# V scales sent with the V codes, the first four groups in a new order, and the up weights ahead of the last O codes

### Which function is being tuned?

```python
def _dequant(codes, scales):                      # GS = 128
    return (codes.astype(float32) - 8.0) * repeat(scales, GS, axis=0)

def attn(h):                                      # NH 32, NKV 8, HD 128
    q = rope((h @ _dequant(q_codes, q_scales)))   # codes 512 x 4096
    k = rope((h @ _dequant(k_codes, k_scales)))   # codes 512 x 1024, each key head for 4 query heads
    v =       h @ _dequant(v_codes, v_scales)     # codes 512 x 1024
    p = softmax(q @ k.T * HD**-0.5 + causal)
    return (p @ v) @ _dequant(o_codes, o_scales)  # codes 4096 x 512

x = x + attn(layernorm(x))
h = layernorm(x)
x = x + (silu(h @ W_gate.T) * (h @ W_up.T)) @ W_down.T   # M = 1792, float16 weights
```

### What does the change do?

V's scales are repeated over the partitions in HBM and packed with V's codes, so that one load of 512 KB per group brings both; the `spread` products, their ScalarE copies and the loads of the scale rows fall away. The first four groups (0 to 3) are written out in an order of their own on every engine, with other PSUM banks for some units (`q_bank`, `v_bank`, `FIRST_OUT_BANK`); from group 4 on the loop is as before. The loads of the first groups are in a new order, three small ones are issued by ScalarE, group 0 is normalised by GpSimd instead of VectorE, half of the first Q cast moves from GpSimd to ScalarE, and up's load is issued ahead of the O codes of the last two groups.

```diff
-VECTOR_NORMALISED = [0, LAST - 1, LAST]
+VECTOR_NORMALISED = [LAST - 1, LAST]
...
+HEAD = 3
 K_BANK = [0, 1]
 Q_BANK = [3, 4, 3, 2]
 V_BANK = 2
-OUT_BANK = [2, 0, 1, 4]
+FIRST_OUT_BANK, OUT_BANK = [0, 1, 2, 4], [2, 0, 1, 4]
...
-        v_codes = ring("v_codes", CODES, [P, KT * P], I32)
-        v_scale = sb("v_scale", [P, GROUPS, KT * P], F32)
...
+        v_codes = ring("v_codes", CODES, [P, 2, KT * P], I32)
...
+        def q_bank(g, h):
+            return ps_pv if h == 2 and g < HEAD else ps_u[Q_BANK[h]]
+        def v_bank(g):
+            return ps_s[0] if g == 0 else ps_u[V_BANK]
...
+                    sp.dma_start(v_codes[n][:].rearrange("p s c -> p (s c)"), vc[g][:, 0:2 * KT * P]).then_inc(d_v[n], 16)
...
-                sp.dma_start(ident[:], eye).then_inc(d_id, 16)
-                sp.dma_start(v_scale_rows, vs).then_inc(d_vs_rows, 16)
-                sp.dma_start(v_scale_all[:], vs_all).then_inc(d_vs, 16)
-                sp.dma_start(unit_scale[:], us).then_inc(d_us, 16)
                 load_k(0)
                 load_q(0, 0)
                 load_q(0, 1)
-                load_v(0)
+                load_k(1)
                 sp.dma_start(rope_tk[:, 0], rope_k).then_inc(d_tab_k, 16)
                 sp.dma_start(rope_tq[:, 0], rope_q).then_inc(d_tab_q, 16)
-                load_k(1)
-                sp.dma_start(out_scale[:], os_).then_inc(d_os, 16)
                 load_q(1, 0)
                 load_q(1, 1)
+                load_v(0)
                 load_k(2)
+                load_q(2, 0)
+                load_q(2, 1)
+                load_v(1)
                 sp.dma_start(mask[:], causal).then_inc(d_mask, 16)
-                for i in range(GROUPS):
-                    if active(i + 1):
-                        load_v(i + 1)
-                    if i and active(i + 2):
-                        load_k(i + 2)
-                    if active(i + 2):
-                        load_q(i + 2, 0)
-                        load_q(i + 2, 1)
-                    if i == LAST - 1:
-                        load_down(0)
-                    if i:
-                        load_o(i - 1)
-                load_o(LAST)
+                load_v(2)
+                for i in range(HEAD, GROUPS):
+                    load_k(i)
+                    if i == HEAD:
+                        sp.dma_start(out_scale[:], os_).then_inc(d_os, 16)
+                    load_q(i, 0)
+                    load_q(i, 1)
+                    load_v(i)
+                    load_o(i - HEAD)
+                load_down(0)
+                load_o(LAST - 2)
                 load_down(1)
                 sp.wait_ge(ln_row, TILES)
                 sp.dma_start(x_res, x_own).then_inc(d_own, 16)
-                sp.wait_ge(q_cast, of_pair(GROUPS - 1, PAIRS - 1))
+                sp.dma_start(up_16[:], wu).then_inc(d_up, 16)
+                load_o(LAST - 1)
+                load_o(LAST)
+                sp.wait_ge(q_cast, of_q_cast(GROUPS - 1, PAIRS - 1))
                 sp.dma_start(gate_16, wg).then_inc(d_gate, 16)
-                sp.dma_start(up_16[:], wu).then_inc(d_up, 16)
...
+                act.dma_start(ident[:], eye).then_inc(d_id, 16)
+                act.dma_start(v_scale_all[:], vs_all).then_inc(d_vs, 16)
+                act.dma_start(unit_scale[:], us).then_inc(d_us, 16)
...
-                spread_to_sbuf(0)
-                spread_to_sbuf(1)
+                cast_q(0, 1)
                 first_k(0)
-                spread_to_sbuf(2)
-                for i in range(GROUPS):
+                for h in range(HPG):
+                    first_q(0, h)
+                turn_tables()
+                first_k(1)
+                cast_q(1, 0)
+                cast_q(1, 1)
+                first_q(1, 0)
+                first_q(1, 1)
+                v_to_sbuf(0)
+                first_q(1, 2)
+                first_q(1, 3)
+                first_k(2)
+                cast_q(2, 0)
+                cast_q(2, 1)
+                v_to_sbuf(1)
+                first_q(2, 0)
+                first_q(2, 1)
...
-                    dve.wait_ge(spread_out, g + 1)
                     if g >= RING:
                         dve.wait_ge(v_mm, g - RING + 1)
-                    product(wv[g % RING][:].rearrange("p k d -> p (k d)"), v_codes[n][:], v_scale[:, g, :]).then_inc(wv_prod, 1)
+                    product(wv[g % RING][:].rearrange("p k d -> p (k d)"), v_codes[n][:, 0], f(v_codes[n][:, 1])).then_inc(wv_prod, 1)
...
+                largest_v_scale_inverse()
+                terms_k(0)
+                other_terms_q(0, 0)
+                other_terms_q(0, 1)
+                terms_k(1)
+                v_weights(0)
+                other_terms_q(1, 0)
+                other_terms_q(1, 1)
+                v_weights(1)
+                terms_k(2)
+                maxima(0, 0)
+                maxima(0, 1)
+                other_terms_q(2, 0)
+                inverse_sums(0)
+                other_terms_q(2, 1)
+                v_weights(2)
+                maxima(1, 0)
+                maxima(1, 1)
+                terms_k(3)
+                other_terms_q(3, 0)
+                output_scales()
...
+                cast_first_q()
+                cast_k(1)
                 pool.wait_ge(tab_turned, 4)
-                for i in range(GROUPS):
+                rope_even_keys(0)
+                rope_even_queries(0)
+                rope_odd_keys(0)
+                rope_odd_queries(0)
+                cast_k(2)
+                rope_even_queries(1)
+                rope_odd_queries(1)
+                rope_even_keys(1)
+                cast_k(3)
+                normalise_probs(0)
+                rope_even_queries(2)
+                rope_odd_queries(2)
+                normalise_probs(1)
+                rope_odd_keys(1)
+                cast_k(4)
+                rope_even_queries(3)
+                rope_odd_queries(3)
...
-                def spread(g):
-                    if g == 0:
-                        pe.wait_ge(d_vs_rows, 16)
-                        pe.wait_ge(ln_32, TILES)
-                    if g >= 3:
-                        pe.wait_ge(spread_out, g - 1 if g > 4 else g - 2)
-                    pe.matmul(spread_banks[g][:], ident[0:GROUPS, g:g + 1].broadcast_to([GROUPS, P]), v_scale_rows,
...
-                spread(0)
-                spread(1)
-                spread(2)
-                for i in range(GROUPS):
+                for h in range(HPG):
+                    q_unit(0, h)
+                k_unit(1, 0)
+                k_unit(1, 1)
+                pe.wait_ge(ln_32, TILES)
+                keep_clock_up(ps_s[1], CLOCK_FIRST)
+                q_unit(1, 0)
+                q_unit(1, 1)
+                v_unit(0)
+                q_unit(1, 2)
+                q_unit(1, 3)
+                keep_clock_up(ps_s[1], CLOCK_FIRST)
+                k_unit(2, 0)
+                k_unit(2, 1)
+                scores(0)
+                v_unit(1)
+                for h in range(HPG):
+                    q_unit(2, h)
+                scores(1)
+                k_unit(3, 0)
+                k_unit(3, 1)
+                q_unit(3, 0)
+                q_unit(3, 1)
+                v_unit(2)
+                transposes(0, 0)
+                transposes(0, 1)
+                values(0)
+                q_unit(3, 2)
+                q_unit(3, 3)
+                transposes(1, 0)
+                transposes(1, 1)
+                output(0, 0)
+                output(0, 1)
+                output(0, 2)
+                output(0, 3)
+                values(1)
+                scores(2)
+                k_unit(4, 0)
+                k_unit(4, 1)
+                v_unit(3)
...
+        "vc": np.stack([a["v_codes"].reshape(KT, P, NKV, P).transpose(2, 1, 0, 3).reshape(NKV, P, -1), np.broadcast_to(
+            a["v_scales"].view(np.int32).reshape(KT, NKV, P).transpose(1, 0, 2).reshape(NKV, 1, -1), (NKV, P, KT * P))], 2),
```

More of the change, by code:

```diff
@@ L201, in layer_kernel @@
         ln_32, ln_hi, ln_lo = sem("ln_32"), sem("ln_hi"), sem("ln_lo")
-        k_cast, q_cast, wv_prod, o_cast, o_cast_last, o_cast_v, down_cast, down_cast_act = (
-            sem(n) for n in ("k_cast", "q_cast", "wv_prod", "o_cast", "o_cast_last", "o_cast_v", "down_cast", "down_cast_act"))
+        k_cast, q_first, q_cast, wv_prod, o_cast, o_cast_last, o_cast_v, down_cast, down_cast_act = (
+            sem(n) for n in ("k_cast", "q_first", "q_cast", "wv_prod", "o_cast", "o_cast_last", "o_cast_v", "down_cast", "down_cast_act"))
         m_chain, m_ones, m_mm = sem("m_chain"), sem("m_ones"), sem("m_mm")
@@ L243, in of_pair, with of_q_cast @@
             return 2 * g + j + 1
+        def q_bank(g, h):
+            return ps_pv if h == 2 and g < HEAD else ps_u[Q_BANK[h]]
+        def v_bank(g):
+            return ps_s[0] if g == 0 else ps_u[V_BANK]
+        def of_q_cast(g, j):
+            return 2 * g + j
         def of_block(g, j, b):
@@ L254, in out_bank @@
                 return ps_pv
```

(209 more changed lines are left out.)

38 lines of the change are left out of this document (12 added, 26 removed).

### What did one profiled run look like?

One profiled execution on the slowest core, in us unless ns is written; L12 is line 12 of the kernel. 1 busy time (PEld: TensorE's weight loads), 2 busy tenths in 40 slices (PEclk: granted clock), 3 DMA queues, 4 the chain that ended last, 5 costly groups with the idle time before them and its releaser, 6 DMA issues.

```text
span 149.8 us, 3752 instructions; the slowest of 8 cores (144.4 to 149.8 us)
## 1 busy us (share of the span) xinstructions
PE 136.3 (91%) x1314; PEld 113.0 (75%) x1314; DVE 105.3 (70%) x358; ACT 101.9 (68%) x251; POOL 83.1 (55%) x96
## 2 busy tenths in 40 slices
PE   5959999999969989999999799999959997999991
PEld 4544445777948978898898698898748895999981
DVE  0850360858994999999999999998976965332332
ACT  3461526737958979999999879979398895423330
POOL 3015004896643679599599699599946606900000
PEclk9985555589999999999999999999999999999999
DMA  4899999999991019929949770070799991000002
GB/s 138 132 236 334 297 300 289 314 322 323 312 325 63 0 22 274 353 84 278 365 133 255 282 275 13 0 269 18 243 214 321 299 416 54 4 0 4 0 0 70
DMA packets 8817, 28.59 MB, mean 191 GB/s; under 512 B 1112, under 2 KB 2008, under 8 KB 7520
## 3 DMA queue, kind: packets, MB, share of 16 engines
q1 hardware_dynamic: 8800, 28.36, 60.5%
HBM read 28.10 MB, written 0.26 MB: 189 GB/s over the span
## 4 chain that ended last, share of the span: by engine, by line
PE 34%; POOL 19%; DMA 15%; issue 12%; DVE 9%; ACT 6%; SPq 3%; DVEq 0%; POOLq 0%; ACTq 0%
DMA up<-wu 12%; PE ps_u L1178 9%; PE ps_s L1077 6%; PE ps_u L961 4%; POOL roped L849 3%; POOL turn L845 3%; POOL prob L856 3%; POOL roped L837 3%; PE ps_pv L1209 2%; PE ps_u L938 2%; DMA x_all<-x 2%; PE ps_u L973 2%; PE ps_s L1209 2%; PE ps_u L1055 2%; SPq L315 2%
## 5 line engine op out<-in xcount | busy, mean ns | idle before, releaser
L679 DVE SCALAR_TENSOR_TENSOR raw<-ps_u,unit_scale,raw 128x128 f32<-128x128 f32 x96 | 27.0, 342 | 8.5 <-ACT raw L410 7.7
L620 DVE SCALAR_TENSOR_TENSOR out_t<-ps_u,out_scale_m,out_t 128x128 f32<-128x128 f32 x84 | 22.9, 340 | 0.9 <-PE ps_u L1055 0.9
L961 PE MATMUL ps_u<-xn_lo,wq 128*128 128x128 f16 x128 | 18.2, 231 | 0.0
L961 PE MATMUL ps_u<-xn_hi,wq 128*128 128x128 f16 x128 | 18.1, 231 | 0.0
L973 PE MATMUL ps_u<-wv,xn 128*128 128x128 f32 x128 | 17.1, 290 | 0.0
L1055 PE MATMUL ps_u<-heads_hi,wo 128*128 128x128 f16 x124 | 16.1, 219 | 1.0 <-ACT v_sb L366 0.9
L973 PEld LDWEIGHTS ps_u<-wv,xn 128*128 128x128 f32 x128 | 16.1, 205 | 0.7 <-issue 0.6
L668 DVE SCALAR_TENSOR_TENSOR raw_k<-ps_u,unit_scale,raw_k 128x256 f32<-128x256 f32 x24 | 11.5, 480 | 6.7 <-ACT raw_k L404 6.1
L1055 PE MATMUL ps_u<-heads_lo,wo 128*128 128x128 f16 x124 | 16.1, 219 | 0.0
L961 PEld LDWEIGHTS ps_u<-xn_hi,wq 128*128 128x128 f16 x128 | 13.2, 104 | 3.8 <-issue 3.8
L425 ACT ACTIVATE prob<-prob,least 128x128 f32<-128x128 f32 (+1 forms) x32 | 14.2, 445 | 0.7
(11 more groups left out here) (142 smaller groups left out, 347.1 us busy)
## 6 DMA issues: line engine op xcount, KB each, us to landing
q_codes<-qc SPq DMA_DIRECT2D x16, 512.0 KB, 9.9
o_codes<-oc SPq DMA_DIRECT2D x8, 1024.0 KB, 7.3
k_codes<-kc SPq DMA_DIRECT2D x8, 256.0 KB, 9.1
v_codes<-vc SPq DMA_DIRECT2D x8, 256.0 KB, 9.0
down<-wd SPq DMA_DIRECT2D x7, 256.0 KB, 7.9
q_codes<-wg SPq DMA_DIRECT2D x1, 1792.0 KB, 13.7
up<-wu SPq DMA_DIRECT2D x1, 1792.0 KB, 18.6
x_all<-x SPq DMA_DIRECT2D x2, 256.0 KB, 3.1
```

The lines of the kernel that those rows point to most:

```text
L620: dve.scalar_tensor_tensor(out=out_t[:, c, :], in0=out_bank(g, h)[:, kcols(c)], scalar=out_scale_m[:, c, HPG * g + h:HPG * g + h + 1], in1 ...
L679: dve.scalar_tensor_tensor(out=row, in0=halves_of(ps_u[Q_BANK[h]][:, kcols(k)]), scalar=unit_scale[:, g, 1 + h, k:k + 1], in1=row, op0=ALU ...
L961: mm = pe.matmul(halves_of(ps_u[Q_BANK[h]][:, kcols(k)]), wq[g % RING][:, h, k, :], halves_of(part[:, k, :])[:, :, 0:EARLY], start=part is ...
```

### How long did it take before?

| what | value |
|---|---|
| time, median of 3 runs (range) | 152.51 us (152.47 to 152.65) |
| the profiled execution: its time, the span of its slowest core | 151.83 us, 149.8 us |
| spans of the eight cores | 144.4 to 149.8 us |
| busy: PE, PEld, DVE, ACT, POOL | 136.3, 113.0, 105.3, 101.9, 83.1 us |
| DMA | 28.59 MB, mean 191 GB/s |

### Faster or slower?

Run time went down by 4.9%.

The kernel after takes 145.93 us (median of 4 runs, 144.12 to 146.76) against 152.49 us before (4 runs, 151.38 to 152.65). The ratio is 0.9508 with a 95% interval of 0.9446 to 0.9569: it leaves out the two slowest of the four runs after, which fell into a slower state of the chip, and by it the change saves 7.5 us, while the 145.93 us still contain those two. The profiled execution took 144.12 us; its cores span 139.7 to 142.0 us, where before they spanned 144.4 to 149.8 us.

The account below looks back on a forecast made before the run. The prediction took TensorE's spread products in the head's chain of waits as the bound, with loads already full there: 11.05 - 2.6 = 8.4 us, plus 0.2 us for up, is 8.6 us; 152.5 - 8.6 = 143.9 us, between 140.5 and 148.5.

Parts of the forecast that it names:

- The main cause: First 35 us: V-scale spread products on TensorE hold 11.05 us of the chain of waits; the change removes them.
- The loop kept its pace: Loop, 60 to 75 us, VectorE busy 14.62 us of 15: untouched, it should keep its pace and only start earlier.
- The forecast's rival: Attention part: if loads bound it all, 2.1 MB more cost 7 us, possibly 154.5 us; slower given 0.06.
- the 2.6 us for the bytes of the packing: Loads ahead of the fourth group's Q codes: 0.79 MB more at 301 GB/s, 2.6 us taken fully from the gain.
- without up moved, the head's gain would stop at the load: At the end: up lands at 126.29 us, last normalised rows at 126.10; unless up moves, the gain stops there.
- The move itself: At the end: issuing up's load earlier is alone worth 0.2 us and lets the head's gain pass.
- the sum of 8.6 us: Whole kernel: 8.4 us from the head plus 0.2 us from moving up, taking 152.5 us to 143.9 us.

### Why was the prediction right in time and sign, and wrong in two of its terms?

The forecast was 143.9 us (140.5 to 148.5); the kernel took 145.93 us, 6.6 us below its 152.49, and by the ratio the change saves 7.5 us.

**The main cause was right: TensorE no longer spreads V's scales.** Before, the chain of waits of the slowest core held 11.05 us of these products, while from 15 to 20 us VectorE worked 2.23 us of 5 and GpSimd not at all. (TensorE's 5 us of that window are not all spreads, as the forecast has it: 1.82 us of the chain there are Q products.) With V's scales packed with its codes, the spread products and their copies gone and the order left as it was, the kernel took 144.35 us against 151.89, as much as the whole change saves. With the eight products put back into the new order, unread, it took 157.44 us, 11.5 us more than the whole change. The loop kept its pace, as forecast: from group 4 to the second layer norm it takes some 50.5 us with or without the change (table below), so what the head gains arrives at the end. The forecast's rival, that the loads bind the whole attention part, did not come true.

**The new order of the first four groups was right to be given no term.** With V packed alone the time is as low as with the whole change, so the order brings nothing that can be measured. It also holds eight products on TensorE that nobody reads, there to keep its clock up, where the old order has four; on core 6 four of them stand in the chain with 2.08 us (from 27.47 us on), and no run takes them out. With the spread products in it the new order is even slower than the old, by 5.6 us. When GpSimd starts its last rope operation of a group, and when the second layer norm starts, over the eight cores of the profiled runs:

| us | before | V packed alone | whole change |
|---|---|---|---|
| group 0 | 25.9 to 30.2 | 20.4 to 21.9 | 24.4 to 26.1 |
| group 2 | 45.8 to 51.0 | 41.2 to 42.4 | 39.5 to 42.0 |
| group 3 | 55.9 to 61.1 | 51.3 to 52.5 | 50.6 to 53.1 |
| group 4 | 66.3 to 71.5 | 61.6 to 62.8 | 61.7 to 64.2 |
| second layer norm | 116.8 to 122.0 | 112.2 to 113.6 | 112.2 to 114.5 |

The new order ends group 0 later and is up to 2 us ahead in group 2; by group 4 that is gone. The timeline of GpSimd on core 6 of the kernel after shows part of how:

```profile
16.96 1.28 POOL L865 TENSOR_TENSOR roped_k<-raw_k,rope_tk 128x512 f32<-128x512 f32 x1 [3.36 <-DVE raw L708]
...
31.17 1.28 POOL L895 TENSOR_TENSOR roped<-roped,turn 128x512 f32<-128x512 f32 x1
...
44.94 1.64 POOL L902 TENSOR_SCALAR prob<-prob,rinv 128x128 f32<-128x128 f32 x4 [1.68 <-DVE rinv L729]
...
56.61 1.64 POOL L902 TENSOR_SCALAR prob<-prob,rinv 128x128 f32<-128x128 f32 x4 [2.27 <-DVE rinv L729]
```

From one normalisation to the next (the last two lines, groups 1 and 2) it takes 11.67 us, with a wait of 2.27 us for VectorE's inverse of the sums of the exponentials; with V packed alone, in the old order, the same step took 54.50 - 44.01 = 10.49 us with a wait of 1.55. Why VectorE is late there, no run shows.

**Wrong: the 2.6 us for the bytes of the packing.** The prediction took the full DMA queues of the first 20 us for a bound and charged 0.79 MB at 301 GB/s. With 256 KB V loads instead of 512 KB the kernel took 145.43 us, the same within the intervals, and on core 6 the first V weights began 0.32 us earlier. So the added bytes cost nothing that the time shows. That does not mean that nobody waits for loads: once the products are gone, loads are what comes last at the start on most cores. With V packed alone, core 0 lost 2.77 us of products ahead of its first Q products, and these began only 0.91 us earlier (13.11 instead of 14.02 us), because the cast of their codes had waited for a load. That load brings Q codes and stands ahead of V's in the queue, so it is a limit that the forecast did not name, and not the bytes that it charged. On five other cores the load of the rope table came last, and it landed no later than before.

The gain stayed below 11.05 us for three reasons that the rows show. The first is these loads. The second is that the last 1.91 us of the products was covered: without it TensorE waited 1.71 us for VectorE at the same point, so the slowest core of before had 9.1 us at the first rope and still 9.1 us one group later. The third is that the time is that of the slowest core, which changes: that core's span went from 149.8 to 140.2 us with V packed alone, but another one then ended last, at 141.5 us. How much each is worth in the time was not taken apart.

**Wrong: "without up moved, the head's gain would stop at the load".** The prediction read up's landing at 126.29 us as fixed. Its issue stood behind the O codes of group 7, which wait for the cast of group 5's, and that cast moves with the loop. With the last loads back in their old order, up was issued at 99.92 us on core 6 instead of 107.70, and the kernel took 143.80 us, no more than with up moved. The move itself, put at 0.2 us, is worth nothing that the time shows, and the gain passed without it.

So the sum of 8.6 us came near the measured 7.5 us partly by luck: a loss of 2.6 us that does not show stood in place of the losses that do.

**Why the slowest core paid most.** The chain of another core of the kernel before, core 0, has the same four pieces:

```profile
11.25 1.91 PE ps_s L1077 x4
13.16 0.86 PE ps_u L1077 x2
...
15.62 3.72 PE ps_s L1077 x4
...
27.70 1.91 PE ps_s L1077 x4
```

The windows from 10 to 15 us of core 0 and of core 6 (length, busy us by engine, PEclk, DMA share, GB/s):

```profile
10.00:15.00 5.00, 5.00 (x29) 3.06 (x30) 1.17 (x6) 2.80 (x6) 2.09 (x2) 0.92 0.99 301
...
10.00:15.00 5.00, 5.00 (x14) 2.84 (x15) 0.53 (x3) 1.13 (x2) 2.09 (x2) 0.54 1.01 307
```

1.91 + 0.86 + 3.72 + 1.91 = 8.40 us there, against 11.05 on core 6, the slowest. The first three spreads ran on core 0 while the granted clock was mostly still up, at 0.92 in this window, and on core 6 at 0.54, so mostly at the lower level (1.2 GHz): two products take 1.91 us at the one and 3.71 at the other. Core 0 spanned 144.5 us, core 6 149.8. Taking the products away brought all cores together, to 139.6 to 141.5 us with V packed alone: core 0 gained 4.5 us by it, core 6 9.6. The gain on the time is large because it is measured on the cores where the products ran slowest. No run keeps the clock up with the products left in, so the clock's share of the 7.5 us stays open.

### What carries over to other kernels?

A broadcast by TensorE of small data can cost more than loading the data already repeated, when the path goes through it: here 2.1 MB more of loads took the place of products, and the kernel became 7.5 us faster. A load that lands last is a bound only if its issue doesn't move with the work, so follow the issue back to its own wait before charging it. A full DMA share says that the queue is busy; which load somebody waits for, and on which core, is read from the idle time of the engines.

### What did the hardware show?

The trace shows each spread, 8 rows against 512 float32 columns, as two records. On core 6 of the kernel before one took 587 ns at the granted clock's upper level and 1056 ns at the lower:

```profile
L1077 PE MATMUL ps_s<-prob,ident x14: 587/1056/1218, 11.8 to 33.8; 8*128 8x512 f32 x14
```

(Columns: duration in ns, min/median/max; start of the first and the last; form.) The Trainium skill, "TensorE: Matmul & The Clock Gate", section "What's actually happening", names two states of the clock, 1.2 and 2.4 GHz. The trace agrees: on this core whole windows show 0.50 or 1.00, with values between (0.54, 0.91) only in the windows where it goes from the one to the other, and the two durations differ by a factor of 1.8.

VectorE's product for V's weights for group 0 took 0.68 us on three cores of the kernel after, 0.75 to 1.02 on four, and 1.79 us on core 6, where it began while GpSimd was working:

```profile
20.11 1.26 POOL L872 TENSOR_TENSOR turn_k<-raw_k,rope_tk 128x512 f32<-128x512 f32 x1 [0.63 <-DVE raw_k L697]
20.13 1.79 DVE L629 SCALAR_TENSOR_TENSOR wv<-v_codes 128x512 f32<-128x512 int32 x1
21.46 1.60 POOL L875 TENSOR_TENSOR roped_k<-roped_k,turn_k 128x512 f32<-128x512 f32 x1
```

It ends at 21.92 us, some 0.55 us after GpSimd's operation (20.11 + 1.26 = 21.37), and GpSimd's next takes 1.60 us where 1.27 is usual. The Trainium skill, "SBUF — State Buffer", section "Terms", states that VectorE and GpSimd share a pair of ports to SBUF that one holds for a whole instruction while the other is blocked. These durations agree with it roughly, and so does the run with V codes alone: there, on core 6, VectorE's product began first (19.81 us) and took 0.68 us, and GpSimd's `turn_k`, from 19.98, took 1.65 us instead of 1.26. No run here takes the overlap away to prove it.

The rows of x landed later in the kernel after. VectorE's second pass over them starts at 4.8 to 6.0 us on the eight cores, against 4.3 to 4.9 before, and on six of the eight cores the chain of waits of the kernel after begins with this load. The order of the first loads differs and three small ones are issued by ScalarE; which of these does it was not tried.
